# Another order of the four lanes' steps in the queues of all five engines

**Profile.** The page is one execution under the profiler, slowest core; times in us unless marked ns, Lnnn a source line. Parts: engine busy times, 40 slices in busy tenths (PEclk is TensorE's granted clock), DMA queues, the critical chain, the costliest instruction groups (busy, mean ns, idle before and its releaser), DMA issues.

```text
span 445.3 us, 7885 instructions; the slowest of 8 cores (434.7 to 445.3 us)
## 1 busy us (share of the span) xinstructions
PE 373.5 (84%) x2433; PEld 242.4 (54%) x2433; DVE 343.1 (77%) x1163; ACT 291.3 (65%) x785; POOL 165.0 (37%) x220
## 2 busy tenths in 40 slices
PE   2889899979996998998988989388886799988556
PEld 1654656646653666665554666267564455545334
DVE  4697563996799766899989657357999899786994
ACT  1117898679887799957798989635242378885213
POOL 5002364686466832656528363436014100011000
PEclk9999999999999999999999999979998899999588
DMA  6970000000000000000000001935665720000001
GB/s 157 273 250 1 2 1 1 1 1 1 0 2 1 1 1 1 0 3 0 1 1 2 1 2 42 197 111 161 189 144 161 198 73 3 1 3 2 0 0 47
DMA packets 21756, 22.71 MB, mean 51 GB/s; under 512 B 2058, under 2 KB 19188, under 8 KB 21492
## 3 DMA queue, kind: packets, MB, share of 16 engines
q1 hardware_dynamic: 21716, 22.22, 18.6%
HBM read 16.87 MB, written 5.24 MB: 50 GB/s over the span
## 4 chain that ended last, share of the span: by engine, by line
PE 42%; DVE 27%; ACT 15%; DMA 7%; issue 4%; POOL 3%; SPq 2%; DVEq 0%
PE banks L881 7%; ACT back L1090 6%; PE banks L888 5%; PE banks L875 4%; PE banks L858 4%; PE banks L826 4%; DVE back L1235 4%; DMA early<-in_c_rope 3%; PE banks L807 3%; ACT front L1102 3%; PE banks L973 3%; PE banks L790 3%; DVE neg_c L1201 3%; POOL back L749 2%; ACT back L1102 2%
## 5 line engine op out<-in xcount | busy, mean ns | idle before, releaser
L749 POOL TENSOR_TENSOR back<-back,rz 128x256 f32<-128x256 f32 x96 | 71.3, 766 | 94.9 <-DVE rz L1249 94.9
L1102 ACT ACTIVATE front<-banks 128x512 f32<-128x512 f32 (+3 forms) x116 | 71.4, 643 | 47.5 <-PE banks L881 27.1
L1102 ACT ACTIVATE back<-banks 128x512 f32<-128x512 f32 (+1 forms) x120 | 56.9, 495 | 36.0 <-PE banks L790 20.1
L1235 DVE CUSTOM_DVE_ANT_0 back<-banks,masks 128x128 f32<-128x128 f32 x192 | 52.7, 331 | 20.8 <-PE banks L826 20.4
L1090 ACT ACTIVATE back<-back,bias,qk_rn 128x128 f32<-128x128 f32 (+1 forms) x128 | 64.8, 510 | 4.0 <-DVE bias L1243 3.9
L703 POOL TENSOR_TENSOR rstd<-rstd,minus_half 128x2 f32<-128x2 f32 x24 | 17.6, 731 | 100.6 <-DVE rstd L1307 100.5
L881 PE MATMUL banks<-wqkv_b,shifted 128*128 128x512 f32 x96 | 50.4, 619 | 4.2 <-DVEq L1380 2.4
L709 POOL TENSOR_TENSOR back<-back 128x512 f32<-128x512 f32 x32 | 40.5, 1276 | 17.8 <-DVE back L1376 17.8
L826 PE MATMUL banks<-front 64*128 64x128 f32 (+2 forms) x384 | 40.6, 334 | 6.1 <-ACT back L1102 5.2
L1201 DVE TENSOR_REDUCE neg_c<-banks 128x2 f32<-128x512 f32 x64 | 41.3, 684 | 5.5 <-PE banks L770 5.2
L858 PE MATMUL banks<-front 128*64 128x128 f32 (+2 forms) x384 | 37.4, 320 | 3.4 <-ACT front L1102 3.2
(11 more groups left out here) (157 smaller groups left out, 785.7 us busy)
## 6 DMA issues: line engine op xcount, KB each, us to landing
bounce<-back SPq DMA_DIRECT2D x24, 192.0 KB, 2.6
front<-bounce SPq DMA_DIRECT2D x16, 288.0 KB
front<-in_c_rows SPq DMA_DIRECT2D x4, 896.0 KB
wqkv_b<-in_wqkv_b SPq DMA_DIRECT2D x2, 768.0 KB
early<-in_wqkv_a SPq DMA_DIRECT2D x3, 256.0 KB, 6.5
w<-in_w SPq DMA_DIRECT2D x2, 341.0 KB
normed<-in_x SPq DMA_DIRECT2D x4, 128.0 KB, 3.9
xpos<-in_c_xpos SPq DMA_DIRECT2D x2, 256.0 KB, 6.2
```

The lines of the kernel that those rows point to most:

```text
L749: last = g.tensor_tensor(weights, weights, rz[L][:, two, t:t + 1].broadcast_to([P, 2, cols.stop - cols.start]), ALU.mult)
L1102: f(dst, src, func).then_inc(sem_taken(L, name), 1)
L1235: last = v.tensor_tensor_reduce(pair_probs[L][:, b, mine], ps(L, name)[:, cols_of(core, t)], masks[:, 0 if core == "A" else 1, mine], -1.0 ...
```

**Starting point.**

- device time, median of 3 runs: 448.01 us (444.31 to 450.68)
- the profiled execution: 447.06 us, span 445.3 us on its slowest core, core 0
- spans of cores 0 to 7: 445.3, 436.4, 444.8, 434.7, 445.1, 442.4, 443.0, 444.2 us
- mean granted TensorE clock, cores 0 to 7: 0.961 to 0.976
- busy, core 0: PE 373.5 us (84%), DVE 343.1 (77%), ACT 291.3 (65%), POOL 165.0 (37%)
- chain that ended last, by engine: PE 42%, DVE 27%, ACT 15%, DMA 7%, issue 4%, POOL 3%
- PE idle for `early<-in_c_rope`: 7.5 us on core 0, 2.4 us on core 1

**Task.**

```python
h = _layernorm(x) * (1 + ca) + sa
x = x + ga * _L0_attn_ref(h, ...)        # stage A: 8 heads of 64, causal softmax
h = _layernorm(x) * (1 + cb) + sb
x = x + gb * _L0_ffn_ref(h, ...)         # stage B: 2 layers (B0, B1): shifted tokens, rotary,
                                         # local attention (window 64), gated GELU
h = _layernorm(x) * (1 + ca) + sa        # second modulation
x = x + ga * _L1_attn_ref(h, ...)        # stage C: 16 heads of 8, rotary, softmax
h = _layernorm(x) * (1 + cb) + sb
x = x + gb * _L1_ffn_ref(h, ...)         # stage D: gate/up/down, weights and inputs rounded to FP4
return x
```

**Patch.** Only the strings of TURNS differ, for all five engines. No instruction is added, taken away or altered; the number of steps of every lane is the same, and within a lane their order too. What differs is how the lanes alternate on each engine. The part of the table for "sync" whole, and the first lines of two others:

```diff
     "sync": (
-        "b a2 b a4 b a3 c a2 b5 a9 b a35 b a7 b a5 b2 a18 b4 a4 b7 c a7 c2 a b a3 b2 c a2 b c b c a b2 c d b a b2 a "
-        "b a b a b2 a2 b2 a b6 a d b7 d c b c b4 c b11 c b8 c b12 c b2 c b11 d c b2 c b c8 b c b d c3 d2 c d c b d2 "
-        "c2 d c8 b c3 s c7 d3 c4 s c14 d c21 d c3 d2 s c d c2 d2 c3 s d4 c s c6 d2 s2 d6 c d14 s c s d9 b c d9 s b "
-        "d4 s d s d10 s d2 s d11 s d3 s d5 s2 d3 s b d2 s d s d a b5 d a3 b a5 b6 a b2 d b4 a6 b a2 b2 a d b5 c d3 a "
-        "c2 b a b d b d a b2 d a2 d a b d2 c d2 b2 a d b2 d3 b2 c a d a d a c d2 c a4 b d a b a c2 a3 d c2 a d c a d "
-        "a c b c d c2 b a2 d b d2 a c b8 c d b2 d4 c2 b11 d b5 c2 d b d2 b d c3 b2 d a b a d b a c d3 a2 d a c a b6 "
-        "a2 b a b2 a c b c b c a2 c a c3 a10 c a c2 a c a4 c d c a2 d2 a2 b c a2 d2 c a c b a2 d2 a2 c d a3 d5 c2 a "
-        "d a d c4 d a c3 d2 b a d8 c d4 b c d a c d3 c3 d c d9 c2 d2 c12 d c10 d c3 d c6 "
+        "b2 a b a4 c b a7 b2 a3 b4 a4 b2 a8 b a b a14 b a18 b a10 b a10 b a b a7 b a2 b c b c b a b a2 c a3 b2 a2 b "
+        "a3 c b2 a c b c b a b c b d b a2 b2 a3 b a b a2 b7 d b6 d c b2 c b c b6 c b c b3 c b14 c b5 d b5 c b15 c b3 "
+        "c4 b c8 d c d2 b d3 c3 s d b c2 d c12 d c6 d c s c d c2 d c9 d c3 s c7 d c18 d c d c d c4 s d c2 d3 c2 s d "
+        "s c2 s d c d7 s d c d6 s d8 s d4 c d s d12 s2 d s d3 s d s d7 s d s d4 s d10 s d5 s d3 b d3 a2 d b2 d3 a b5 "
+        "a b d a2 b2 a3 b2 a b5 d b2 a4 b3 a5 b a b7 d2 c b c d c a d b d a d2 a b d a2 b d3 c b2 a b d a d b d2 b "
+        "d2 c a b d c b c d b2 c d2 c a c b c d a c a3 d a2 c2 a d a4 d a d a2 c d b c d b a c d b c b3 c b4 d2 b c "
+        "d2 b d b d2 b10 c2 b5 d c d b3 a c d c d b a2 b a d2 c a d2 c a b a2 b5 a b a c a b3 c2 b c a2 c a3 c a c a "
+        "c3 a6 d a2 c a2 c2 a4 d b d2 a2 c d a3 c b c a3 d a2 d c2 d a2 d2 c d3 a c d3 a2 c6 d b a d c d b d4 c d4 c "
+        "d3 a d3 c d6 c3 d c2 d2 c d5 c d c4 d c25 "
     ),
...
     "tensor": (
-        "a2 s a b4 a c4 a3 b2 a3 c a s b c a c s b s c b2 c3 b a3 b s a c a b c d b d a d2 b a2 d2 s d s b d3 a d b "
+        "s a2 c b a4 b a b a c b2 c a2 b s c2 a s c b a b c s c b c2 b s c b a3 b s a b a c2 d b d a d b d s a d a "
...
     "vector": (
-        "a3 b2 a2 b2 a c b c2 a c a2 c a2 c2 b s b a s b s2 c s2 d b c s c s c2 b s c s a s b s a s3 a s b a s4 a2 "
+        "a5 b a b2 c b c a c b a c b2 a2 c2 a s2 a c s2 b s d c s c s c s b s3 b c2 s2 b a b s a c s a s a s b s3 a2 "
...
```

**Estimate beforehand.** PE, busy 84% of the span, was taken as work that order can't remove, so only waits could shrink: 448 - 8.5 (early loads) - 2 (rest of the table), about 437 us, 8 times in 10 between 424 and 450.

**Effect.** Change in run time: -0.94%.

| | before | after |
|---|---|---|
| device time, median of 14 runs each | 447.42 us (444.31 to 450.68) | 443.56 us (442.07 to 444.67) |
| ratio after / before, 95% interval | | 0.9906 [0.9879, 0.9933] |
| spans of cores 0 to 7 | 445.3, 436.4, 444.8, 434.7, 445.1, 442.4, 443.0, 444.2 us | 440.1, 440.3, 441.4, 441.9, 437.4, 438.2, 441.6, 440.1 us |
| PE's wait for rope_c, cores 0 to 7 | 7.5, 2.4, 7.7, 1.8, 6.4, 5.1, 4.5, 6.7 us | none on any core |

The kernel became 3.9 us faster, 0.9%. In some executions of any of these kernels one die or both ran at a lower clock and took some per cent longer, and all ratios and mean spans here leave those out. The time lies inside the stated range, but 11 us of gain were forecast. One size given above must be mended: the 896 KB of constant rows are those of each lane, not of the four lanes together.

The account below looks back on a forecast made before the run.

Parts of the forecast that it names:

- The wait: At stage C of the first lane, PE stood 7.5 us for rope_c on core 0; early shared loads take that away.
- term "8 to 9 us": Core 0's gain from early shared loads: the 7.5 us wait, some low clock, and lane b's rows loading alone.
- The low clock that the prediction counted in: In the 18 us from 274 us the granted clock fell to 0.88; early loads take some of that away.
- 2.4 us of wait on core 1: Same rope_c wait on core 1, only 2.4 us; set aside because that core doesn't set the time.
- The 2 us for the rest of the table: Hundreds of other moved steps, in the bounce stretch and thin end: counted as 2 us gain, without a price from rows.
- The rival that the prediction named: Last 100 us: one lane's step holds another; 8 us return, 10 more, 458 us; slower by over 2%: chance 0.10.

**Why the direction was right and the size wrong.**

The main cause of the measured gain is that the shared loads w_c and rope_c are issued earlier. Before, they stood in the transfer queue behind the constant rows of lane b, which could not be loaded before lane b had finished layer B1, and went out at 274.9 us; now they go out at 118 us. With only that put back in the new table the kernel took 1.0040 of the time of before instead of 0.9906, 6.0 us more (4 to 8 us by the two intervals); with only that done in the old table it took 0.9863 [0.9764, 0.9963].

**The wait was found and named rightly.** The prediction said that PE stood 7.5 us for rope_c on core 0 and that the new queue order takes that away. The profile after has no wait for it on any core.

**The term "8 to 9 us" was mis-sized.** The prediction took for the whole kernel what core 0 would gain. The early loads measured 6.0 us in the new table and 6.1 us (ratio 0.9863, wide) alone in the old one; with the whole new string of the transfer queue and the old orders of the computing engines the gain was 3.2 us (ratio 0.9929). The step that failed is the one from core 0 to the kernel. For core 0 the sum was good: with the early loads alone its span fell from 445.3 to 437.3 us. The low clock that the prediction counted in was real too. In the 18 us from 282 us the granted clock was 0.81 on the six cores that had waited 4.5 us or more, and 1.00 on the two that had waited 1.8 and 2.4 us (core 0, then core 3 of the kernel before):

```profile
282.00:300.00 18.00, 10.42 (x70) 8.12 (x69) 7.94 (x28) 7.11 (x23) 6.96 (x10) 0.81 0.61 150
```

```profile
282.00:300.00 18.00, 15.51 (x118) 12.55 (x119) 12.92 (x41) 9.89 (x29) 12.32 (x18) 1.00 0.69 187
```

The first eight matmuls behind the wait took 3.6 to 3.8 us on those six cores and 2.0 us on the other two. But the time is that of the slowest of eight cores. PE's wait for rope_c was 1.8 to 7.7 us by core, and in the profile of before the spans went with it: 434.7 us with 1.8 us of wait, 442.4 with 5.1, 445.3 with 7.5. When the wait went, the fastest core ended where the fastest had ended before (434.7 us on core 3, 434.5 us on core 7 with the early loads alone), the late ones came down, and another difference between the cores set the end: the slowest was then a core that hardly had waited in the profile of before (core 1, 436.4 us then, 440.3 us now). It had run at a granted clock of 0.89 between 20 and 50 us, did 133 matmuls in 26.01 us of busy time where the fastest did 157 in 25.94, and came to stage C 3 us later. The prediction even had the number, 2.4 us of wait on core 1, and set it aside because that core didn't set the time; it had to be asked what the other cores would set once the wait was gone.

**How long each core waited was set by how fast the loads landed.** The constant rows of a lane are 896 KB and were issued 0.5 us ahead of 384 and 512 KB of shared data. On every core PE came to the matmul that needs rope_c 8.9 us after the first of these issues. rope_c, the last issued, released it 16.4 us after that issue on core 0 (at 290.8 us) and 10.7 us after it on core 3; if all 1792 KB were in by then, that is 112 and 172 GB/s. That is where the range of 1.8 to 7.7 us comes from. The Trainium skill, "DMA: Bandwidth & Descriptors", section "Measured (HBM→SBUF, 128 partitions, SWDGE, issued from GpSimd)", says that two cores that stream from one memory domain at once each get about half of its bandwidth. An equal share alone would not make the cores differ as they do here, and no run here loads on one core alone, so whether sharing set these rates is not shown. The same page's "Rules for kernel authors" advises issuing a DMA early and waiting on its semaphore late; the 6.0 us are what that was worth here.

**The 2 us for the rest of the table were not there; the rest is a small loss.** The prediction counted them without a row behind them. The rest of the new table, with the loads put back late, took 1.0040 [1.0004, 1.0076] of the time of before, a loss of 1.8 us where 2 us of gain stood in the sum. With the new orders of the computing engines and the old order of the queue (loads early) the kernel took 0.9926; with the old engine orders and the new queue 0.9929; with both new 0.9906, all intervals overlapping. The mean span of the eight cores is a finer measure: 437.7 us with the early loads alone in the old table, 441.1 us with the new orders of the computing engines added, and 439.9 us with the whole new table; with the new orders up to about 265 us and the old ones behind, it was 437.5 us. The traces show the exchange: in the kernel after lane b's constant rows go out at 268.7 to 271.3 us, where they went out at 272.1 to 274.4, and then PE is busy 78.4 to 79.9 us between 250 and 350 us on its eight cores, where the old table with early loads alone had 82.9 to 84.3 us. The lead into stage C is spent in it. Which steps of stage C spend it was not isolated.

**The rival that the prediction named**, a hold of one lane by another in the last 100 us with 458 us as its price, did not come: the kernel after ran within 442.07 to 444.67 us. Part of its gain is that its cores end closer together: on average the slowest core ended 1.8 us behind the mean of the eight, where in the kernel before it was 4.3 to 4.8 us.

**What to carry to other kernels.**

In an in-order queue, look first for a shared load that stands behind one lane's private wait; moving it costs one token in the order and was worth 6.0 us here, while the rest of the rewritten schedule lost 1.8 us. Size the gain of a removed wait not from the slowest core but from all cores: list the wait and the span of each, subtract, and take the largest of what is left. In the profile of before that leaves 438.7 us on core 4 instead of 445.3 us on core 0, a gain of 6.6 us, where 6.1 and 6.0 us were measured; on the new table with late loads it leaves 442.2 instead of 448.4 us, a gain of 6.2 us. It counts neither the clock that comes back nor the scatter of the other cores, so it is an estimate. A schedule that brings one stage forward should be judged by the work done in a fixed stretch behind it, not by how early the stage starts.

**What the runs showed of the hardware.**

In the first tens of microseconds the granted clock differs between the cores, and so does the time at which they reach stage C. Between 20 and 50 us of the kernel before, cores 1, 3, 4 and 5 had a mean granted clock of 1.00 and cores 0, 2, 6 and 7 one of 0.94, so part of that stretch at the lower of the two levels (1.2 instead of 2.4 GHz). The first four issued lane b's constant rows at 272.1 to 272.5 us, the other four at 273.7 to 274.4 us, with the same program and the same amount of data. In the kernel after the four cores at 1.00 did so at 268.7 to 269.8 us and the two at 0.87 at 270.8 and 271.3 us; of the two at 0.94 one did so at 269.1 and one at 271.2 us. That the clock is the cause was not tried by an experiment; it is the difference that the profile shows.

In the two kernels that load rope_c late, the longer waits of PE were followed by a lower granted clock: 0.81 in the 18 us from 282 us on the six cores of the kernel before that had waited 4.5 to 7.7 us, and 0.84 to 0.92 in the 22 us from 278 us on the three cores of the new table with late loads that had waited 3.0 to 6.2 us. Behind the shorter waits both occur: 1.00 behind 1.8 and 2.4 us, and 0.92 and 1.00 on two cores that had both waited 2.2 us. With the loads early and nothing to wait for, all eight cores of the old table kept 1.00 there.
